# An attention kernel's TensorE list: where the three products of probabilities and values of the second group of heads stand

### What is the reference?

```python
h = _L0_tok_ref(x, L0_tok_W, L0_tok_b)
h = jnp.concatenate([h, txt], axis=1)
h = h + _L0_attn_ref(_layernorm(h, axis=-1), L0_attn_Wq, L0_attn_bq, ...)
h = h + _L0_ffn_ref(_layernorm(h, axis=-1), L0_ffn_w_gate, L0_ffn_w_up, L0_ffn_w_down)
...
att = jnp.einsum('bhqd,bhkd->bhqk', q, k) * scale
att = jnp.where(mask, att, jnp.float32(-jnp.inf))
att = jax.nn.softmax(att, axis=-1)
y = jnp.einsum('bhqk,bhkd->bhqd', att, v)
```

### What was edited?

In the list of the middle iterations the three steps of group 1 leave their places and stand next to each other, where the last of them was shortly before ("max", 1, 0, 4). Nothing else moves, and no other list changes.

```diff
 PE_STEPS = [
-    ("max", 2, 6, 2), ("tok", 2), ("max", 2, 2, 2), ("tok", 2), ("max", 2, 0, 2), ("tok", 1), ("attend", 1, 0),
-    ("exp", 2, 0), ("max", 1, 4, 4), ("xnT", 0), ("xnT", 1), ("exp", 2, 1), ("attend", 1, 1), ("tok", 1),
-    ("max", 2, 4, 2), ("tok", 1), ("exp", 3, 2), ("tok", 1), ("attend", 1, 2), ("max", 1, 0, 4), ("exp", 3, 1),
+    ("max", 2, 6, 2), ("tok", 2), ("max", 2, 2, 2), ("tok", 2), ("max", 2, 0, 2), ("tok", 1), ("exp", 2, 0),
+    ("max", 1, 4, 4), ("xnT", 0), ("xnT", 1), ("exp", 2, 1), ("tok", 1), ("max", 2, 4, 2), ("tok", 1),
+    ("exp", 3, 2), ("tok", 1), ("attend", 1, 0), ("attend", 1, 1), ("attend", 1, 2), ("max", 1, 0, 4),
...
```

More of the change, by code:

```diff
@@ L148 @@
 PE_STEPS = [
-    ("max", 2, 6, 2), ("tok", 2), ("max", 2, 2, 2), ("tok", 2), ("max", 2, 0, 2), ("tok", 1), ("attend", 1, 0),
-    ("exp", 2, 0), ("max", 1, 4, 4), ("xnT", 0), ("xnT", 1), ("exp", 2, 1), ("attend", 1, 1), ("tok", 1),
-    ("max", 2, 4, 2), ("tok", 1), ("exp", 3, 2), ("tok", 1), ("attend", 1, 2), ("max", 1, 0, 4), ("exp", 3, 1),
[L152 to L158, removed]
+    ("max", 2, 6, 2), ("tok", 2), ("max", 2, 2, 2), ("tok", 2), ("max", 2, 0, 2), ("tok", 1), ("exp", 2, 0),
+    ("max", 1, 4, 4), ("xnT", 0), ("xnT", 1), ("exp", 2, 1), ("tok", 1), ("max", 2, 4, 2), ("tok", 1),
+    ("exp", 3, 2), ("tok", 1), ("attend", 1, 0), ("attend", 1, 1), ("attend", 1, 2), ("max", 1, 0, 4),
+    ("exp", 3, 1), ("qk", 0), ("max", 0, 0, 8), ("tok", 1), ("exp", 2, 3), ("qk", 1), ("exp", 3, 0),
+    ("max", 0, 8, 8), ("neg", 0), ("qk", 2), ("exp", 2, 2), ("max", 2, 14, 2), ("tok", 1), ("qk", 3),
+    ("max", 2, 10, 2), ("exp", 3, 3), ("attend", 2, 0), ("attend", 2, 1), ("attend", 2, 2), ("max", 2, 8, 2),
+    ("tok", 1), ("attend", 3, 0), ("attend", 3, 1), ("attend", 3, 2), ("v", 0), ("exp", 0, 1), ("max", 1, 12, 4),
+    ("turn", 0), ("exp", 0, 3), ("turn", 1), ("tok", 1), ("exp", 0, 0), ("max", 1, 8, 4), ("turn", 2),
+    ("exp", 0, 2), ("v", 1), ("max", 2, 12, 2), ("turnback", 0), ("exp", 1, 0), ("turnback", 1), ("attend", 0, 0),
+    ("attend", 0, 1), ("attend", 0, 2), ("v", 2), ("exp", 1, 1), ("neg", 1), ("proj", 0), ("exp", 1, 3),
+    ("proj", 1), ("exp", 1, 2),
 ]
```

### What did one profiled run look like?

How to read it: one execution, slowest core, us unless ns; L and a number is a source line. 1 busy time by engine, 2 the same in 40 slices (tenths; PEclk the granted TensorE clock), 3 DMA queues, 4 the chain that set the end, 5 groups by cost and what they waited for, 6 DMA issues and landing times.

```text
span 1684.7 us, 38169 instructions
## 1 busy us (share of the span) xinstructions
PE 1602.5 (95%) x14471; PEld 1350.1 (80%) x14471; DVE 1415.4 (84%) x2865; ACT 937.8 (56%) x1715; POOL 901.0 (53%) x1434
## 2 busy tenths in 40 slices
PE   4799999999999999999999998759999999999998
PEld 4688788878878878878887886448999999999997
DVE  4678888888888888888888887549999999999997
ACT  2466677677667667667766766433344334434343
POOL 5567767776776776777677676302222222222222
PEclk8999999999999999999999999769999999999999
DMA  4324324333343442433433332301211111121111
GB/s 140 101 80 131 118 91 121 114 108 105 118 120 96 126 119 86 129 113 100 115 115 112 101 108 86 81 28 53 63 57 61 60 61 60 57 63 58 60 57 48
DMA packets 139612, 152.52 MB, mean 91 GB/s; under 512 B 19238, under 2 KB 134566, under 8 KB 139430
## 3 DMA queue, kind: packets, MB, share of 16 engines
q1 hardware_dynamic: 139430, 150.08, 30.0%
HBM read 51.32 MB, written 34.01 MB: 51 GB/s over the span
## 4 chain that ended last, share of the span: by engine, by line
PE 89%; DVE 6%; issue 1%; ACT 1%; POOL 1%; DMA 0%; SPq 0%; POOLq 0%; DVEq 0%
PE banks L64 14%; PE banks L66 13%; PE banks L65 13%; PE banks L1571 10%; PE banks L1192 9%; PE banks L1244 9%; PE banks L1222 8%; PE banks L1195 4%; DVE maxima L878 4%; PE banks L1579 3%; PE banks L1256 2%; PE banks L1156 1%; PE banks L1267 1%; PE banks L1561 1%; DMA w_in<-in_w_mlp 0%
## 5 line engine op out<-in xcount | busy, mean ns | idle before, releaser
L64 PE MATMUL banks<-rounded 128*128 128x324 f32 (+3 forms) x1510 | 529.6, 351 | 16.4 <-POOL rounded L59 11.7
L878 DVE TENSOR_REDUCE maxima<-banks 128x2 f32<-128x648 f32 (+2 forms) x448 | 382.5, 854 | 133.6 <-PE banks L1195 128.8
L66 PE MATMUL banks<-rounded 128*128 128x324 f32 (+3 forms) x1510 | 480.4, 318 | 0.0
L65 PE MATMUL banks<-rounded 128*128 128x324 f32 (+3 forms) x1510 | 479.2, 317 | 0.0
L1075 ACT ACTIVATE probs<-banks 128x648 f32<-128x648 f32 (+2 forms) x512 | 336.7, 658 | 182.1 <-PE banks L1222 176.5
L753 POOL TENSOR_SCALAR_AFFINE_SELECT probs<-probs 128x256 f32<-128x256 f32 (+2 forms) x512 | 237.3, 472 | 207.6 <-ACT probs L1075 207.6
L64 PEld LDWEIGHTS banks<-rounded 128*128 128x128 f32 (+1 forms) x1510 | 272.9, 181 | 55.8 <-issue 20.6
L65 PEld LDWEIGHTS banks<-rounded 128*128 128x128 f32 (+1 forms) x1510 | 273.9, 181 | 13.8
L66 PEld LDWEIGHTS banks<-rounded 128*128 128x128 f32 (+1 forms) x1510 | 271.2, 180 | 14.2
L1192 PE MATMUL banks<-kst,qst 96*128 96x324 bf16 (+2 forms) x1536 | 246.0, 251 | 22.0 <-DVE maxima L878 18.9
L1420 POOL TENSOR_TENSOR probs<-probs 128x64 f32<-128x64 f32 x81 | 24.0, 296 | 421.2 <-DVE probs L1480 421.2
(11 more groups left out here) (112 smaller groups left out, 2770.7 us busy)
## 6 DMA issues: line engine op xcount, KB each, us to landing
qst<-parts SPq DMA_DIRECT2D x192, 162.0 KB, 2.9
kst<-parts SPq DMA_DIRECT2D x192, 162.0 KB, 2.7
early<-in_xT SPq DMA_DIRECT2D x32, 588.0 KB, 4.3
early<-xq_dram SPq DMA_DIRECT2D x81, 128.0 KB, 2.0
probs<-h_dram SPq DMA_DIRECT2D x81, 128.0 KB, 2.2
out_rows<-probs SPq DMA_DIRECT2D x81, 128.0 KB, 1.7
h_dram<-h_rows SPq DMA_DIRECT2D x32, 256.0 KB
xq_dram<-x_n SPq DMA_DIRECT2D x32, 256.0 KB
```

The lines of the kernel that those rows point to most:

```text
L64: pe.matmul(dst, a[0], b[0], start=start, stop=False)
L65: pe.matmul(dst, a[0], b[1], start=False, stop=False)
L66: return pe.matmul(dst, a[1], b[0], start=False, stop=stop)
L878: dve.tensor_reduce(maxima[half][0:rows, c, h:h + nh].rearrange("p (a h) -> p a h", a=2), src, AX.X, ALU.max).then_inc(maxp_free, 1)
```

### How fast was the old version?

| what | before |
|---|---|
| time, median of 3 runs (lowest to highest) | 1686.41 us (1684.88 to 1689.87) |
| span of the profiled execution | 1684.7 us |
| TensorE matmul busy | 1602.5 us, 95% |
| TensorE weight load busy | 1350.1 us, 80% |
| VectorE busy | 1415.4 us, 84% |
| ScalarE busy | 937.8 us, 56% |
| GpSimd busy | 901.0 us, 53% |
| mean granted TensorE clock, share of full | 0.978 |
| products of probabilities and values (L1244), records, busy | 3072, 171.2 us |
| row maxima (L878), reductions, busy | 448, 382.5 us |

### What did the forecast say?

TensorE was taken as the bound (95% busy), with VectorE's reductions setting the pace locally. 30 middle images x 0.26 = 7.8 us on 1686.4 gave 1694.2; predicted was 1694.0 us, range 1683 to 1700.

### What happened to the run time?

The edit cost 0.53% of the run time.

The changed kernel took 1697.22 us (median of 6 runs, 1690.89 to 1697.78) against 1686.43 us for the kernel before (6 runs). The ratio is 1.0053, 95% interval 1.0038 to 1.0069: slower by about 9 us; the two medians lie 10.8 us apart.

What follows compares the result with a forecast made beforehand.

Steps and rivals of the forecast that it cites:

- What joining saves: Group 1's three attend steps per middle image: 1.62 us apart, 1.20 joined, saving 0.42 us of TensorE.
- the other side: Earlier ScalarE and q, k operands let later steps run denser, keeping 0.42 us per image: 1673.8 us; faster by over 0.3%: 0.13.
- Which waits appear: At the max step at 728.25: TensorE, ready 1.29 us sooner at 726.96, waits for the reduction ending at 727.58.
- How much lead is left at the second step: At the max step at 728.25: TensorE starts at 727.64, a lead of 0.61 us, not 1.29.
- The balance: At the next max step behind the joined group: 1.20 - 0.33 - 0.61 = 0.26 us later.
- Whether the delay stays: Behind that max step TensorE and VectorE are both packed, so the 0.26 us delay stays in 30 middle images.
- Slack of several tenths on ScalarE and GpSimd: Around the joined group in middle images: both engines have several tenths of slack; the group's masks are long done.
- The sum: Over the middle images: 30 x 0.26 = 7.8 us slower, 1686.4 + 7.8 = 1694.2 us.

### Why was the prediction right?

The changed kernel took 1697.22 us where 1694.0 had been predicted, in a range of 1683 to 1700, and slower by more than 0.3% was the likeliest outcome.

The main cause: the three attend steps of group 1, joined and late, no longer fill two stretches in which VectorE still reads the one score buffer, and TensorE waits there: 112 waits for the row maxima between 100 and 1000 us, 22.9 us in all, where there had been 56 and 9.2 us. The time per image went from 32.27 to 32.54 us, +0.27 us, and 30 middle images make 8.0 of the some 9 us. With VectorE's statistics moved behind the reduction that holds TensorE, and nothing else of the changed kernel touched, it took 32.14 us per image and 1685.49 us in all: the loss is gone.

The steps of the prediction, one by one. Places within an image are counted from the last wait for the maxima that both kernels have, called the last old wait here: 723.95 us in the trace of the kernel before, 728.99 in that of the changed kernel.

- What joining saves. Predicted was the difference of the durations, 1.62 - 1.20 = 0.42 us of TensorE per image, and the joined group did take 1.21 us. From start to start the saving is larger, so this term was sized too small. The max step behind the place of the third product (730.07 us in the kernel before) came 0.50 us sooner when the whole group was joined where its first product had stood, counted from the last old wait; that kernel took 1683.95 us. With the first product in its old place and only the other two joined, the pair took 0.66 us for 0.54 + 0.33 alone, 0.21 less, but that max step came 0.28 us sooner and the kernel gained 0.29 us per image, 1679.83 against 1687.43 us. The 0.42 is not in the sum of the forecast, only in the outcome named as the other side. In the Trainium skill (TensorEngine Tiling (Array Packing), Key Properties) a change of tiling mode drains TensorE. These products use 32 columns of the array and their neighbours 68 to 128. The traces agree so far as a product group costs more when it stands alone; no run separates the drain from the rest.
- Which waits appear. The prediction named one, ahead of the max step behind the second gap (728.25 us in the kernel before), and had TensorE ready for it 1.29 us sooner. It left out a wait at the max step behind the first gap (725.83 us), which costs 0.39 us in the changed kernel. So TensorE was ready for the second step only 1.03 us sooner (732.26 - 728.99 = 3.27 us after the last old wait, where the step had stood at 4.30). The sum does not suffer, since the end of the second reduction decides both cases. It is that later event which made the forecast safe, not a count of the waits: with the first product joined to the second and the third in place, the first wait alone appeared, and the kernel lost 0.17 us per image.
- How much lead is left at the second step. Predicted 0.61 us, since the reduction there is held by VectorE's statistics. Measured: the step stands 3.69 us behind the last old wait (732.68 - 728.99), where before it was 4.30 (728.25 - 723.95), a lead of 0.61. The reduction itself did not move.
- The balance. Predicted 0.26 us later at the next max step, the whole group in place of its third step: it stands 6.38 us behind the same point (735.37 - 728.99) where it had been 6.12 (730.07 - 723.95).
- Whether the delay stays. Predicted yes, all of it; measured +0.27 per image. From that max step to the same old wait of the next image it is 26.15 us before (32.27 - 6.12) and 26.16 after (32.54 - 6.38). The reason given, that TensorE and VectorE are both packed there, holds for TensorE; VectorE sat idle 1.32 us ahead of its reduction at 736.15, waiting for TensorE's scores.
- The other side, that later steps would run denser and the saving be kept, did not happen: the same 26.15 and 26.16 us show it.
- Slack of several tenths on ScalarE and GpSimd. For the change itself no loss appeared there. It is not there for a kernel that is faster: with the whole group at the early place, TensorE had 0.39 us of the image in hand when it came to the split maxima of GpSimd, and lost 0.28 there.
- The sum. 30 x 0.26 = 7.8 us; measured were some 9 by the ratio, 10.8 between the medians and 10.9 between the two profiled executions. The difference lies behind the middle images (672.4 against 669.0 us to the end), which the prediction put at nothing. A part of it goes with TensorE's granted clock: 0.976 against 0.978 in the two executions, where runs of the kernel before took 1684.22 us at 0.979 and 1689.70 to 1689.86 at 0.973. The rest is open.

### What carries over to other kernels?

A saving on the busiest engine counts only from the moment at which that engine would have been let on. Before filler work is moved out of a gap, find the event that releases the next step, here the end of a reduction, and add up: saving, minus the filler's time that turns into waiting. If part of the filler is enough to cover the gap, join only the rest, or reorder the engine that sets the gap. Here the first took 1679.83 us, 7.6 less than the kernel before, and the second 1685.49 us, 1.9 less, where the whole joining by itself had lost some 9.

### What was not expected?

A mask of GpSimd on 128x256 values took 0.41 us in the kernel before (at 732.52) and 1.00 us in the kernel with the group at the early place, in each of five images looked at (for instance at 729.70). VectorE ran an operation with two tensors as inputs at 730.14, and in the kernel before the same operation started after the mask's end (733.24, the mask ended at 732.93). The Trainium skill (GPSIMD Engine Reference, Specifications) tells of contention between GpSimd and VectorE when VectorE has two inputs in SBUF. Such an operation did run while the long mask did, yet it began only as a mask of 0.41 us would have ended (730.11), and no run separates the cause.

Two kernels whose middle images differ by 0.1 us each (32.44 and 32.54 us) took the same time, 1696.95 and 1697.22 us. The first is the kernel with the first product joined to the second, the other the changed kernel. The part behind the middle images varied between 668.5 and 672.8 us over the six profiled executions, and the runs of one kernel spread over 5.6 us with the granted clock. So a difference of 3 us in the whole says nothing of the middle images, and the time per image does.
